# Second product of a fixed-point feed-forward: weights stationary, and its sums turned back

## The diff under test

The second product takes a 128x128 block of w2 as the stationary operand and the 400 columns of the hidden tile as the moving one, two products for each tile. Its sums come out with channels on partitions. ScalarE reads them out of PSUM and adds the bias (now one value for each partition), VectorE rounds them in SBUF, TensorE turns them back with eight transposes for each group of four batches, and VectorE adds the turned sums to x straight from PSUM. The bias comes in by one small strided load in place of two rows.

```diff
 def output_tiles(k):
     q, f = k // FT, k % FT
-    for i in range(QUAD):
-        if f == 0 and i % 2 == 0:
-            if q >= 2:
-                pe.wait_ge(fy_read, PAIRS * (q - 2) + i // 2 + 1)
-            pe.matmul(tiles[:, i // 2, :, :], ones[0:1, 0:S], f_b2, start=True, stop=False)
-        last = pe.matmul(tiles[:, i // 2, i % 2, :], hidden[k % RING_H][:, i * S:(i + 1) * S],
-                         f_w2[:, f, :], start=False, stop=(f == FT - 1 and i % 2 == 1))
+    for g in range(G):
+        if f == 0 and q >= 2:
+            pe.wait_ge(sum_read, G * (q - 2) + g + 1)
+        last = pe.matmul(out_sums[q % 2][:, g, 0:N], f_w2[:, f, g * 128:(g + 1) * 128],
+                         hidden[k % RING_H], start=(f == 0), stop=(f == FT - 1))
+        if f == FT - 1 and g == 0:
+            last.then_inc(half_made, 1)
+    last.then_inc(out_made, 1)
+
+def turn_outputs(q):                      # after output_tiles, where k % FT == 6; the last one at the end
+    for i in range(PAIRS):
+        if q >= 1:
+            pe.wait_ge(x_final, PAIRS * (q - 1) + i + 1)
+        for g in range(G):
+            pe.wait_ge(y_fixed, G * q + g + 1)
+            for j in range(2):
+                at = (2 * i + j) * S
+                last = pe.transpose(turned[i][:, j, g * 128:(g + 1) * 128], y[g][:, at:at + S], ident[:])
+        last.then_inc(pair_made, 1)

+def read_sum(q, g):                       # ScalarE, ahead of the bias of tile 8q + 12
+    ...
+    act.activation(sums[g], out_sums[q % 2][:, g, 0:N], ACT.Identity, bias=fb2[:, g:g + 1])

-def read_output(q, i):                    # VectorE
-    ...
-    dve.tensor_scalar(y[i], out_tiles[q % 2][:, i, :, :], ROUND, ROUND, ALU.add, ALU.subtract)
+def fix_sum(q, g):                        # both g together, at f == 4
+    dve.wait_ge(sum_read, G * q + g + 1)
+    if q >= 1:
+        dve.wait_ge(pair_made, PAIRS * q)
+    dve.tensor_scalar(y[g], sums[g], ROUND, ROUND, ALU.add, ALU.subtract).then_inc(y_fixed, 1)

 def add_final(q, i):                      # now at f == 6 and 7, was 5 and 7
-    dve.wait_ge(fy_read, n + 1)
-    dve.scalar_tensor_tensor(out=x[:, b:b + 2, :], in0=y[i], scalar=tg[0:S, 3:4],
+    dve.wait_ge(pair_made, PAIRS * q + i + 1)
+    dve.scalar_tensor_tensor(out=x[:, b:b + 2, :], in0=turned[i], scalar=tg[0:S, 3:4],
                              in1=x[:, b:b + 2, :], op0=ALU.mult, op1=ALU.add)
```

More of the change, by code:

```diff
@@ L83, in flamingo_kernel @@
         fb1 = sb("fb1", [128, FT])
+        fb2 = sb("fb2", [128, G])
         bq1 = sb("bq1", [128, G])
@@ L167, in flamingo_kernel @@
         PAIRS = QUAD // 2
-        f_w1, f_w2, f_b2, wo1, bo1, oT, biased, raw, fixed, seg, g0, g1, chord, hidden, y = carve(
-            (G * F, FT * C, 2 * C, G * C, C, G * S, C) + 6 * (DEEP * N,) + (RING_H * N, PAIRS * 2 * C))
+        f_w1, f_w2, wo1, bo1, oT, biased, raw, fixed, seg, g0, g1, chord, hidden, sums, y = carve(
+            (G * F, FT * C, G * C, C, G * S, C) + 6 * (DEEP * N,) + (RING_H * N, G * N, G * N))
         f_w1 = f_w1.rearrange("p (g n) -> p g n", g=G)
         f_w2 = f_w2.rearrange("p (f c) -> p f c", c=C)
-        f_b2 = f_b2[0:1, :].rearrange("p (j c) -> p j c", j=2)
         wo1 = wo1.rearrange("p (g c) -> p g c", c=C)
@@ L181, in flamingo_kernel @@
         hidden = several(hidden, RING_H, N)
-        y = [piece[0:S, :].rearrange("p (j c) -> p j c", j=2) for piece in several(y, PAIRS, 2 * C)]
+        sums, y = several(sums, G, N), several(y, G, N)
         rows_ps = ctx.enter_context(nc.psum_tensor("rows_ps", [128, 2, 512], F32))
@@ L190, in flamingo_kernel @@
         y_ps = st_ps[0:S, 2, 0:C]
-        out_tiles = [st_ps[0:S, 0:2, :].rearrange("p i (j c) -> p i j c", c=C),
-                     a_ps[0:S, 0:2, :].rearrange("p i (j c) -> p i j c", c=C)]
+        out_sums = [st_ps, a_ps]
+        turned = [bank.rearrange("p (j c) -> p j c", c=C) for bank in (st_ps[0:S, 2, :], o_ps[0:S, :])]
         wq_in = sem("wq_in")
@@ L301, in flamingo_kernel @@
         pair_made = sem("pair_made")
-        fy_read = sem("fy_read")
+        half_made = sem("half_made")
+        sum_read = sem("sum_read")
+        y_fixed = sem("y_fixed")
         x_final = sem("x_final")
@@ L461, in _ @@
                         sp.dma_start(f_w2, t["f_w2"].rearrange("(f p) n -> p f n", p=128)).then_inc(ffn_in, 16)
-                        for j in range(2):
-                            sp.dma_start(f_b2[:, j, :], t["f_b2"].unsqueeze(0)).then_inc(ffn_in, 16)
+                        sp.dma_start(fb2[:], t["f_b2"].rearrange("(g p) -> p g", p=128),
+                                     allow_slow_non_contiguous=True).then_inc(ffn_in, 16)
                 for b in range(B):
@@ L693, in segment_ends @@
                         act.activation(g[p], seg[p], ACT.Gelu, bias=gelu_bias[:, i:i + 1]).then_inc(ends_made, 1)
+                def read_sum(q, g):
+                    if g == 0:
+                        act.wait_ge(half_made, q + 1)
+                    else:
+                        act.wait_ge(out_made, FT * (q + 1))
+                    if q == 0:
+                        act.wait_ge(ffn_in, 16 * 3)
+                    else:
+                        act.wait_ge(y_fixed, G * (q - 1) + g + 1)
+                    act.activation(sums[g], out_sums[q % 2][:, g, 0:N], ACT.Identity, bias=fb2[:, g:g + 1])\
+                        .then_inc(sum_read, 1)
                 act.wait_ge(biases_made, 2)
@@ L699, in _ @@
                 for k in range(TILES):
+                    if k >= FT + LAG - 1 and (k + 1) % FT == LAG:
+                        for g in range(G):
+                            read_sum((k + 1) // FT - 1, g)
                     if k + 1 < TILES:
@@ L707, in _ @@
                         read_group(1, k - 2)
+                for g in range(G):
+                    read_sum(QUADS - 1, g)
             @block.tensor
@@ L949, in hidden_tile @@
                     if k == 0:
-                        pe.wait_ge(ffn_in, 16 * 4)
+                        pe.wait_ge(ffn_in, 16 * 3)
                         pe.wait_ge(rows_read, HEAD_PAIRS * 2 * B)
@@ L963, in output_tiles @@
                     q, f = k // FT, k % FT
-                    tiles = out_tiles[q % 2]
                     pe.wait_ge(hid_made, k + 1)
@@ L969, in output_tiles @@
                         pe.wait_ge(xg_read, 2 * 6)
-                    for i in range(QUAD):
-                        if f == 0 and i % 2 == 0:
-                            if q >= 2:
-                                pe.wait_ge(fy_read, PAIRS * (q - 2) + i // 2 + 1)
-                            pe.matmul(tiles[:, i // 2, :, :], ones[0:1, 0:S], f_b2, start=True, stop=False)
-                        last = pe.matmul(tiles[:, i // 2, i % 2, :], hidden[k % RING_H][:, i * S:(i + 1) * S],
-                                         f_w2[:, f, :], start=False, stop=(f == FT - 1 and i % 2 == 1))
-                        if f == FT - 1 and i == 1:
-                            last.then_inc(pair_made, 1)
-                    last.then_inc(out_made if f < FT - 1 else pair_made, 1)
+                    for g in range(G):
+                        if f == 0 and q >= 2:
[9 more added lines that the diff above has]
+                            pe.wait_ge(x_final, PAIRS * (q - 1) + i + 1)
+                        for g in range(G):
+                            pe.wait_ge(y_fixed, G * q + g + 1)
+                            for j in range(2):
+                                at = (2 * i + j) * S
+                                last = pe.transpose(turned[i][:, j, g * 128:(g + 1) * 128], y[g][:, at:at + S],
+                                                    ident[:])
+                        last.then_inc(pair_made, 1)
                 def step(layer, b):
@@ L1114, in _ @@
                         output_tiles(k - LAG)
+                    if k >= FT and k % FT == 6:
+                        turn_outputs(k // FT - 1)
+                turn_outputs(QUADS - 1)
             @block.vector
@@ L1555, in fix_hidden @@
                     if k >= RING_H:
[L1556 to L1560, removed]
+                        dve.wait_ge(out_made, k - RING_H + 1)
                     dve.tensor_scalar(hidden[k % RING_H], chord[p], ROUND, ROUND, ALU.add, ALU.subtract)\
                         .then_inc(hid_made, 1)
-                def read_output(q, i):
[L1565 to L1570, removed]
+                def fix_sum(q, g):
[3 more added lines that the diff above has]
+                    dve.tensor_scalar(y[g], sums[g], ROUND, ROUND, ALU.add, ALU.subtract).then_inc(y_fixed, 1)
                 def add_final(q, i):
-                    n = PAIRS * q + i
                     b = QUAD * q + 2 * i
-                    dve.wait_ge(fy_read, n + 1)
-                    dve.scalar_tensor_tensor(out=x[:, b:b + 2, :], in0=y[i], scalar=tg[0:S, 3:4],
+                    dve.wait_ge(pair_made, PAIRS * q + i + 1)
```

(13 more changed lines are left out.)

## The computation

```python
def float2fix(x, mantissa_bits):                 # mantissa_bits = 8
    s = jnp.float32(2.0 ** mantissa_bits)
    q = jnp.round(x * s) / s
    ...
h = jnp.einsum('bsd,df->bsf', x, w1) + b1        # 256 -> 1024
h = float2fix(h, 8)
h = pwlin_gelu_basic(h, 8, 8)                    # piecewise-linear GELU, segments of 0.25
h = float2fix(h, 8)
out = jnp.einsum('bsf,fd->bsd', h, w2) + b2      # 1024 -> 256
return float2fix(out, 8)
# and then: x = x + tanh(g_ffn[1]) * out
```

## The kernel as it stood

| what | value |
|---|---|
| median of 3 runs | 962.97 us |
| the profiled execution, its own time | 964.23 us |
| its span in the profile | 962.4 us |
| mean granted TensorE clock | 0.961 |
| busy: TensorE matmul / VectorE / ScalarE / GpSimd | 94% / 65% / 48% / 10% |
| granted clock at 845 to 855 us | 0.55 |
| granted clock at 855 to 906 us / 906 to 935 us | 1.00 / 0.94 |
| L486 on GpSimd, 128x400, mean of 32 | 1416 ns |

### One profiled run, no edit

How to read it: one execution, slowest core, us unless ns; L and a number is a source line. 1 busy time by engine, 2 the same in 40 slices (tenths; PEclk the granted TensorE clock), 3 DMA queues, 4 the chain that set the end, 5 groups by cost and what they waited for, 6 DMA issues and landing times.

```text
span 962.4 us, 22181 instructions
## 1 busy us (share of the span) xinstructions
PE 901.0 (94%) x8619; PEld 683.6 (71%) x8619; DVE 626.5 (65%) x1359; ACT 458.8 (48%) x933; POOL 94.2 (10%) x73
## 2 busy tenths in 40 slices
PE   4699999999898999999999989999999988699996
PEld 3467777777567988888898757777777765466664
DVE  3768888888853433333334568888888876457886
ACT  2346666766544221111122346666756554656663
POOL 0010101010100000000000001010100100023452
PEclk9779999999979999999999979999999999979999
DMA  5567676667644534344442545556555450000001
GB/s 132 108 153 150 141 156 140 145 136 154 129 125 150 178 137 169 133 168 139 152 155 70 112 106 98 118 128 123 125 113 104 80 101 3 1 2 1 17 18 34
DMA packets 92670, 105.98 MB, mean 110 GB/s; under 512 B 8819, under 2 KB 84019, under 8 KB 92467
## 3 DMA queue, kind: packets, MB, share of 16 engines
q1 hardware_dynamic: 89251, 102.62, 44.2%
q10 hardware_dynamic: 3316, 1.95, 0.8%
HBM read 57.10 MB, written 1.64 MB: 61 GB/s over the span
## 4 chain that ended last, share of the span: by engine, by line
PE 89%; DVE 6%; issue 2%; DMA 2%; ACT 1%; POOL 0%; SPq 0%; DVEq 0%; ACTq 0%
PE st_ps L927 11%; PE rows_ps L832 10%; PE o_ps L866 8%; PE st_ps L849 8%; PE st_ps L912 6%; PE rows_ps L912 6%; PE st_ps L725 5%; PE st_ps L726 4%; PE rows_ps L957 4%; PE a_ps L786 4%; PE a_ps L788 4%; PE o_ps L780 3%; PE st_ps L975 3%; PE a_ps L975 2%; DVE rowmax L1259 2%; PE a_ps L815 2%
## 5 line engine op out<-in xcount | busy, mean ns | idle before, releaser
L1259 DVE TENSOR_REDUCE rowmax<-rows_ps 100x2 f32<-100x722 f32 x256 | 232.4, 908 | 76.8 <-PE rows_ps L832 72.5
L556 ACT ACTIVATE probs<-st_ps 128x400 f32<-128x400 f32 (+1 forms) x384 | 164.8, 505 | 104.1 <-PE st_ps L849 103.6
L832 PE MATMUL rows_ps<-stack 96*128 96x361 bf16 x512 | 127.1, 331 | 20.0 <-DVE rowmax L1259 18.9
L481 POOL TENSOR_TENSOR parts<-krest,parts 128x722 bf16<-128x722 f32 x32 | 47.5, 1483 | 732.1 <-ACT parts L529 732.1
L927 PE MATMUL st_ps<-expert_w,stack 128*100 x512 | 115.9, 379 | 0.0
L849 PEld LDWEIGHTS st_ps<-stack 99*128 99x128 bf16 x1536 | 85.7, 100 | 23.6 <-DMA stack<-mT 4.7
L849 PE MATMUL st_ps<-stack 99*128 99x100 bf16 x1536 | 95.5, 212 | 3.8 <-DMA stack<-mT 3.5
L927 PEld LDWEIGHTS st_ps<-expert_w,stack 128*100 128x100 f32 x512 | 83.1, 167 | 22.2
L624 ACT ACTIVATE stack<-stack 128x800 f32<-128x800 f32 x32 | 27.8, 870 | 144.2 <-DVE stack L1320 144.2
L832 PEld LDWEIGHTS rows_ps<-stack 96*128 96x128 bf16 x512 | 40.8, 101 | 74.2 <-DVE rowmax L1259 50.4
L866 PE MATMUL o_ps<-probs,v 128*32 128x100 f32 (+1 forms) x3072 | 91.3, 256 | 0.0
(11 more groups left out here) (164 smaller groups left out, 1377.1 us busy)
## 6 DMA issues: line engine op xcount, KB each, us to landing
stack<-parts SPq DMA_DIRECT2D x256, 172.9 KB, 4.5
stack<-in_e_w SPq DMA_DIRECT2D x21, 1024.0 KB, 5.1
parts<-in_e_w SPq DMA_DIRECT2D x11, 1024.0 KB, 5.2
expert_w<-in_e_w SPq DMA_DIRECT2D x16, 512.0 KB, 4.6
context<-in_ctx SPq DMA_DIRECT2D x32, 192.0 KB, 3.6
context<-in_ctx SPq DMA_DIRECT2D x32, 78.8 KB, 3.8
expert_w<-in_f_w SPq DMA_DIRECT2D x2, 1024.0 KB
out_x<-x SPq DMA_DIRECT2D x16, 100.0 KB
```

The lines of the kernel that those rows point to most:

```text
L556: act.activation(probs[c % P_BUFS][0:rows, kt, :], st_ps[0:rows, kt, 0:CHUNK * S], ACT.Exp, scale=SCALE).then_inc(exp_done, 1)
L832: last = pe.matmul(rows_ps[:, j, 0:SC], stack[r][0:SROWS, of_head(h, 0, 128)], stack[r][0:SROWS, of_head(h, S, SC)], start=True, stop=True)
L1259: dve.tensor_reduce(rowmax[:, i:NH:HG], rows_ps[0:S, :, 0:SC], AX.X, ALU.max).then_inc(rows_read, 1)
```

## Timing with the edit

The kernel now needs 1.7% less time.

The changed kernel takes 948.23 us, the median of 5 runs (947.98 to 950.25). The kernel before took 965.41 us in the 5 runs beside them (962.42 to 966.52). The ratio is 0.9826, 95% interval 0.9807 to 0.9845: 17.2 us less by the medians. The profiled execution took 950.09 us and spans 948.0, against 964.23 and 962.4 of the profile before.

A forecast was written before the change was run, and what follows sets the result against it. TensorE was taken to pace the last feed-forward: 18.5 us saved (columns 10.5, bias rows 8), less 4 for transposes and about 1 at the end, gave -13.5; 4.5 taken back gave 954 us, range 948.5 to 962.

The forecast's parts named there:

- TensorE sets the pace before: Last feed-forward: TensorE is busy all 27.00 us of a four-batch group, VectorE 20.39 and ScalarE 18.23.
- The bias rows are worth about 8 us: One-row bias products in the last feed-forward: removal saves 6.2 us for three of four groups, about 8 with the first.
- Columns: 0.39 us a tile, 10.5 us of 12.5 to count: Second product at 400 columns: 1.34 for 1.73 us, 12.5 over 32 tiles; about 2 in the last five not counted.
- Turning: 0.17 us a transpose, 4 us in the stream, 1 at the end: Eight added transposes a group: 4 us for the 24 not at the end; extra steps lengthen the end about 1 us.
- 4.5 us come back: Last feed-forward: the ScalarE, GpSimd and VectorE loop probably paces some tiles and transposes may wait, returning 4.5 us of gain.
- The clock is withdrawn because TensorE waits in short gaps: Strongest way to a slower time: ten more microseconds at 0.55 clock in two groups, about 9 us each, ending at 968.
- TensorE's sum: TensorE's net change in the last feed-forward: 18.5 us saved, less 4 for transposes and about 1 at the end, -13.5 us.

The follow-up runs named there:

- the second experiment: The changed kernel streaming 512 columns again, each 400-column product of the second product followed by one of 112 unread columns; 958.27 us, ratio to before 0.9919.

## Afterwards

### Why the prediction was right in its direction and low in its size

The prediction was 954 us, with a range of 948.5 to 962 and a chance of 0.78 of faster. Measured were 948.23 us, just beyond the lower end. Nine us less were forecast. Measured were 14.7 less than the 962.97 us that the forecast started from, and 17.2 less than the 965.41 us of the kernel before in the runs beside the changed one. The main cause is the one it named: before the change TensorE's own products set the pace of the last stage, and the change takes two pieces off TensorE. With the one-row bias products alone taken out, the kernel before fell from 965.88 to 955.69 us, 10.2 us. With the columns of the second product alone put back to 512, the changed kernel rose from 948.23 to 958.27 us, 10.0 us. Together that is 20.2. About 2 of it is the second experiment's own, whose split products made a tile 0.06 us dearer than before, and what the change adds (reading, rounding, turning) comes off, 0.7 us by the difference of the two experiments: 17.2 fits.

Point by point:

- *TensorE sets the pace before.* Right. Both experiments moved the time by TensorE's products while VectorE's work stayed.
- *The bias rows are worth about 8 us.* Too low; they are worth 10.2. Four groups of two rows at 1.03 us are 8.2 us, and the first group's rows took 3.26 us, not 2.06, at half clock, which makes 9.4. In the other three groups the rows also cut the second product in two halves of 1.04 us, 0.35 us more than its 1.73. The trace of before had both; the prediction took some 2 us for the first group and nothing for the cut.
- *Columns: 0.39 us a tile, 10.5 us of 12.5 to count, before anything comes back.* The size of a product was right: two of 400 columns take 1.34 us. But the tile went from 3.07 to 2.85 us in the middle groups, not to 2.68, and the columns were worth about 8 us net (10.0 measured, less the 1.9 of the experiment's own), where 10.5 less the 4.5 that come back, 6.0, were forecast.
- *Half clock.* This term was missing from the sum. In the trace of before, the first pieces of the last stage took 9.85 us where 5.48 would be their time at full clock, and the following turning piece 2.37 for 1.76: 5.0 us lost. In the trace after the same loss was 2.0 us:

```profile
847.71 2.10 PE st_ps L991 x4
849.81 2.54 PE rows_ps L976 x4
852.36 1.76 PE a_ps L962 x16
```

The stretch at 845 to 855 us had a granted clock of 0.55 before and 0.83 after. The trace of before also has 1.7 us of slow products at a later group change (1.86 and 2.22 us for 1.04 and 1.34), which the trace after has not. Most of that had only moved: counted as length times what the granted clock lacks of 1.00, the trace of before lost 3.5 us between 780 and 816 us, ahead of the changed code, and the trace after 6.8. From 780 us to the end it is 11.7 before and 10.1 after. The runs say much the same. The mean granted clock is 0.962 to 0.964 in the 5 of the changed kernel. In 16 further runs of the kernel before it is 0.956 (968.83 us) to 0.966 (959.62 us), at the median 0.960. By this an estimated 36.0 us of a run are missing clock after and 38.6 before, so 2 to 3 us of the gain may be the clock's. No run says whether the lighter kernel earns them or whether it is chance.

- *Turning: 0.17 us a transpose, 4 us in the stream, 1 at the end.* The size was wrong. Transposes follow each other every 0.11 us, 0.87 us a group, 2.6 us in the stream; most of the 273 ns of a record overlaps with its neighbours. With the turning done three times the kernel took 954.23 us, 6.0 more for 4 x 1.75 us of TensorE, so turning is paid for, not hidden.
- *4.5 us come back because the loop of VectorE, GpSimd and ScalarE paces some tiles.* Right, and about the right size: with GpSimd's difference cut to a tenth of its columns the changed kernel fell to 940.97 us, by 7.3. In the middle groups 1 us each was held back, in the last 3; the rest is mostly the first group, which ran at full clock there. That VectorE's rows would be stretched or held by GpSimd was said. Not said was that this wait is the pace: VectorE and GpSimd take turns, and 0.85 us of most 2.85 us tiles is VectorE waiting.
- *The clock is withdrawn because TensorE waits in short gaps.* Did not happen; the two stretches below had a granted clock of 1.00 with such gaps in them. Its price was also loose: 10 us of TensorE's work at 0.55 take 18.2, so 8.2 more and not 9, and 968 us is reached only from TensorE's sum alone (949.5), not from 954.

So the step that failed is TensorE's sum of -13.5 us: its terms were mis-sized and all on the same side. The bias rows at 8 us measured 10.2. The columns, 6.0 net of what comes back, measured about 8. What the change adds, 5 us with 4 of them for turning, measured 0.7 by the difference of two experiments, while the trace has 2.6 us of transposes ahead of the end: 1 to 4. That is 5 to 8.5 us, against 5.7 (from 962.97) or 8.2 us (from 965.41) that were missed. The half clock of the stretches, not counted at all, is part of it; no run separates it. The difference of 2.4 us between these two is luck of the start: the forecast began from the median of 3 runs, and two more runs moved it to 965.41.

The changed kernel in two stretches of the last stage (length, then busy time of TensorE's products PE and weight loads PEld, of VectorE, ScalarE and GpSimd, granted clock, DMA share, GB/s):

```profile
882.00:906.00 24.00, 24.00 (x80) 12.98 (x78) 24.00 (x45) 19.10 (x35) 11.29 (x9) 1.00 0.06 18
905.00:929.00 24.00, 24.00 (x79) 12.97 (x78) 24.00 (x46) 19.50 (x35) 11.33 (x9) 1.00 0.06 17
```

VectorE is busy for all 24.00 us, where it had 20.39 of 27 before. TensorE is shown as busy throughout too, but its records overlap: a piece of two products shown as 1.51 us is followed by the next one 1.34 us after its start. Waits of the changed kernel, 874 to 925 us:

```profile
ACT expert_w L695 <- DVE expert_w L1559: 9.0, 15, 1.1
PEld a_ps L991 <- DVE expert_w L1588: 4.8, 10, 0.6
PEld st_ps L991 <- DVE expert_w L1588: 3.9, 8, 0.5
```

TensorE's weight loads waited 18 times for VectorE's hidden tile. A busy engine in such a row is thus not yet the one that sets the pace, nor one that is at work all the time: VectorE's contains 0.85 us of waiting for GpSimd in most tiles.

The columns bear out what the Trainium skill says in "FP8 and Floating Point Precision" (TensorE Precision Notes): a true fp32 product goes through the array in four passes. By that, 400 columns at 2.4 GHz are an estimated 0.67 us. The trace agrees: 1.34 us for two such products at a granted clock of 1.00. The stationary side, 100 or 128 columns wide, does not enter, which is why 2 x 400 streamed columns are cheaper than 4 x 256.

### What to carry to other kernels

Where TensorE sets the pace, count streamed columns: choose as stationary the operand that leaves fewer columns to stream in total, and give a bias to the engine that reads the sums anyway, if it has room. Price such a change piece by piece from start-to-start spacing, not from the length of single records, and look where the trace has a stretch at half clock, for a piece there takes double (2.67 us for 1.34), but such a stretch may lie elsewhere in the next execution. Then ask what the next limit is. Here it stood 0.17 us a tile above TensorE's own 2.68 us, and it was an engine that had looked 76% busy.

### What the hardware showed beyond that

VectorE and GpSimd did not work at the same time on the 128x400 operations of this stage. A one-input VectorE operation of 0.35 us took 1.20 us when issued beside GpSimd's subtraction, and a two-input one of 0.56 us took 1.40; both ended 0.2 to 0.4 us after GpSimd's record. GpSimd's subtraction itself took 1.36 us when it was released during a two-input VectorE operation, and 1.03 to 1.04 with VectorE idle. In the kernel before, at 945.06 us, it was GpSimd that waited: released during such an operation, it took 1.72 us, while two VectorE steps issued after it took 0.36 each. The two-input form is therefore no way around the wait: with the segment step in that form the kernel took 955.16 us.

This agrees with the Trainium skill, "SBUF — State Buffer" (Who interferes with whom): VectorE and GpSimd share a pair of ports, which is held as an exclusive lock, and a VectorE operation with two SBUF inputs contends with a GpSimd operation that reads SBUF. By the same section a VectorE operation with one SBUF input contends only in a mode that uses two ports, which a `tensor_scalar` can enter. No row names the mode; the segment step's 0.35 us, beside 0.56 for the two-input form on the same 128x400 elements, fits it. The additions to x, which take one input from PSUM, ran beside GpSimd at their full speed (0.74 us beside L488 at 887.79), and a segment step behind one of them waited less.

Three-fold turning cost 1.8 to 2.1 us a group for 1.75 us of added transposes, although a middle group took TensorE 22.4 us when nothing else held it up and 23.3 in the changed kernel. Over the two middle groups of that trace ScalarE waited 6 times for the first product, 4.3 us in all, which it does not in the changed kernel, and TensorE's weight loads still waited 8 times, 5.5 us, for the hidden tile. So each limit held in turn. Why the 0.9 us did not take up part of it stays open.
